# A decoder layer on eight cores: the order of TensorE's small products, and x loaded by halves of its rows

## The chip, the cores and the metric

The kernel runs on all eight cores of one Trainium2 chip, one program on every core, each with its own inputs. No core speaks to another. The time is that of the slowest core, in device microseconds (us), as the median of several executions. The cores of a chip do the same instructions, so what one of them needs longer than the others counts in full.

## The reference

One pre-norm decoder layer over four sequences of 256 tokens with 128 features: causal self-attention with 8 heads of 16 and a small geometric term in the scores, cross-attention with one head over 1601 context rows of 64 features, and a mixture of 8 experts (each token takes two) plus a shared expert, with exact GELU.

```python
def reference(x, ctx_512, ...):
    # _L0_attn_ref
    qkv = (x @ w_qkv).reshape(B, T, 3, H, hd)
    scores = jnp.einsum('bhqd,bhkd->bhqk', q, k) * scale
    scores = jnp.where(causal[None, None], scores, -jnp.inf)
    geo = q_proj[..., :, None] * k_proj[..., None, :]
    scores = scores + head_scales[None, :, None, None] * geo
    out = jnp.einsum('bhqk,bhkd->bqhd', jax.nn.softmax(scores, axis=-1), v).reshape(B, T, C)
    return out @ w_out
...
    x = x + _L0_attn_ref(_layernorm(x), ...)
    x = x + _L0_xattn_ref(_layernorm(x), ctx_512, ctx_512, ...)
    x = x + _L0_ffn_ref(_layernorm(x), ...)
```

## The kernel before

Each core has half of one sequence: 128 "own" tokens, for which it computes the whole layer. It also has the other 128 tokens of that sequence, for which it computes only keys and values. Everything fits in the on-chip memory, so there is no tiling loop over tokens: every engine has one straight list of instructions, written by hand, and waits on named semaphores. The order of the work is that of the code of each engine, and the queues of SyncE (SP) and ScalarE (ACT) issue the loads in the order in which they are written.

The stages that the change touches:

- **Start.** TensorE (PE) runs `WARM_START` products of ones while the loads are under way. VectorE (DVE) takes mean and variance of the own tokens (`x_in`) and of the others (`x_other`), then subtracts the means. Each of its two `bn_stats` waits for its own load, but everything behind them waits for both. GpSimd (POOL) raises the two variances to the power -1/2 (`rstd`). PE transposes the centred tokens to `xcT`.
- **Queries and keys.** `q_raw` is the own tokens times the query weights, `k_bank` all tokens times the key weights. `root` is the transposed `rstd`, which scales keys and queries. ACT copies `q_raw` and `root` out of PSUM, PE multiplies `q_raw` by `geo` (the geometric term), and DVE scales the result to `k` and `q`. The `mask(h)` products put the causal mask into the scores' banks ahead of the scores.
- **Self-attention.** ACT takes the exponentials of the 8 heads in turn (L679), PE transposes them (`turned(n)`, L465), DVE and ACT copy them to `probsT`, and PE sums values over keys (`sum_heads`, L472). In between stand four products of weights alone: `wout_bank` (L494), `w2_bank` (L495) and two of one column each into `b2_bank` (L496, L497).
- **Query of the cross-attention.** The output product (L521, L522), its copy `x2cT`, `wv_bank` (L523), the query product (L526), the transposed `rstd` (L402 into `qx_rstd_bank`) and DVE's `qx_part` (L836) and `qx`, on which the cross-attention's scores wait.

Behind these come the cross-attention over 13 tiles of the context, and nine experts, whose weights were loaded meanwhile. `busy(to, n)` is n products of ones that nobody reads. PSUM has eight banks of 512 columns, and `bank(n, lo, hi)` names columns of one. Matmuls in f32 take two passes each, which is why the profile counts two for one call (a transpose takes one).

Of the kernel before, what the change touches and what calls it, by code (L numbers as in the profile page):

```python
# [22 lines left out]
P = 128  # L23
C = 128
H, D = 8, 16
T = 2 * P
# [33 lines left out]
WARM_KEYS = 3  # L60
WARM_SCORES = 4
WARM_WAIT = 1
WARM_QUERY = 9
WARM_CROSS = 3

# [24 lines left out]
def decoder_half(nc, x_pack, x_rest, key_pack, geo_pack, w_v, cross_pack, ctxT, ctx, ffn_pack, down_b, expert_w, out):  # L90
    with ExitStack() as st:
# [8 lines left out]
        def bank(n, lo=0, hi=BANK):  # L100
            return banks[:, n * BANK + lo:n * BANK + hi]
# [31 lines left out]
        def cf(name):  # L133
            return cross_in[:, c_at[name]]
# [111 lines left out]
        root_bank, q_raw_bank, q_bank, k_bank = bank(4, T, 2 * T), bank(6, 0, P), bank(6, P, 2 * P), bank(7, 0, T)  # L246
# [21 lines left out]
        turned_bank = [bank(0), bank(1), bank(3)]  # L268
        last_bank = [bank(7, 0, T), bank(4, 0, T)]
        heads_bank, rden_bank = bank(6, 0, P), bank(1, 0, P)  # L270

        x1_bank = bank(0, 0, V + 1)
        wout_bank, w2_bank, b2_bank = bank(2, 0, V), bank(2, V, 2 * V), bank(2, 2 * V, 2 * V + 2)
# [3 lines left out]
        wv_bank, x2_bank = bank(1, 2 * P, 2 * P + V), bank(5, 0, V + 1)  # L277
# [25 lines left out]
        def _(sp):  # L303
            sp.dma_start(x_in[:], x_pack).then_inc(x_loaded, 16)
# [85 lines left out]
        def _(pe):  # L390
# [15 lines left out]
            def mask(h):  # L406

                mm(score(h), identb[:], masks[:], start=True, stop=False)  # L408
# [7 lines left out]
            mask(0)  # L416
            pe.wait_ge(key_loaded, 16)
            pe.wait_ge(own_ready, 1)
            mm(q_raw_bank, kf("wq"), xcT[:, 0:P], start=True, stop=True).then_inc(q_raw_filled, 1)  # L419

            pe.wait_ge(rstd_ready, 1)
            turned_column(root_bank[:, 0:P], rstd[:, 0, 0:1])
            turned_column(root_bank[:, P:T], rstd[:, 0, 1:2]).then_inc(root_turned, 1)
# [6 lines left out]
            mask(4)  # L430
            mask(6)
            pe.wait_ge(root_ready, 1)
# [57 lines left out]
            turned(2)  # L490
# [4 lines left out]
            mm(w2_bank, cf("wqT"), cf("wkT_twice_bk"), start=True, stop=True)  # L495
            mm(b2_bank[:, 0:1], cf("wkT_twice_bk")[:, 0:P], cf("bq"), start=True, stop=True)  # L496
            mm(b2_bank[:, 1:2], centre[:, 1:V], cf("bv"), start=True, stop=True).then_inc(weights_filled, 1)  # L497
# [24 lines left out]
            mm(x2c_bank, wout[:, 1:V], oT[:], start=False, stop=True).then_inc(x2c_filled, 1)  # L522
            mm(wv_bank, cf("wvT_twice"), centre[:], start=True, stop=True).then_inc(wv_filled, 1)  # L523
            pe.wait_ge(w2_ready, 1)
# [6 lines left out]
            pe.wait_ge(wv_ready, 1)  # L531
# [113 lines left out]

        @block.scalar
        def _(act):
            a = nc.scalar

            def copy(dst, src, scale=1.0):  # L650
                return a.activation(dst, src, ACT.Copy, scale=scale)  # L651
# [6 lines left out]
            act.dma_start(x_other[:], x_rest).then_inc(other_loaded, 16)  # L658
            act.dma_start(geo_in[:], geo_pack).then_inc(geo_loaded, 16)
            act.wait_ge(x_loaded, 16)  # L660
            copy(masks[:, P:T], xf("seen").to_broadcast([P, P])).then_inc(seen_ready, 1)
            act.wait_ge(xc_turned, 1)
            copy(xcT[:, 0:P], bank(4, 0, P)).then_inc(own_ready, 1)
            act.wait_ge(q_raw_filled, 1)
            copy(q_raw[:], q_raw_bank).then_inc(q_raw_ready, 1)
            act.wait_ge(root_turned, 1)
            copy(root[:], root_bank).then_inc(root_ready, 1)
# [21 lines left out]
            copy(b2[:], b2_bank).then_inc(b2_ready, 1)  # L689
# [3 lines left out]
            copy(wv[:], wv_bank).then_inc(wv_ready, 1)  # L693
            act.wait_ge(qx_filled, 1)
# [53 lines left out]
        def _(dve):  # L748
# [17 lines left out]
            dve.wait_ge(x_loaded, 16)  # L766
            d.bn_stats(bn[:, 0, :], xf("x_own"))
            dve.wait_ge(other_loaded, 16)
# [236 lines left out]
```

## Time and profile before

| | us |
|---|---|
| median of 3 runs | 49.49 |
| the three runs | 54.58, 49.38, 49.49 |
| the profiled execution, its own time | 49.68 |
| span of the slowest core in it (core 1) | 47.8 |
| spans of the eight cores in it | 47.2 to 47.8 |

The span runs from the first to the last instruction of a core. The profiled execution's own time is 1.9 us longer than its longest span. That rest is outside the instructions and the change does not touch it. The profiled execution is 0.2 us above the median of the runs, so a sum made against it is carried over as a difference.

### The profile page before, as it was taken

The numbers are of one execution on the slowest core, as the hardware profiler recorded it, in microseconds if no ns is written. First come the engines' busy times: TensorE is split into PE (matmuls) and PEld (weight loads), VectorE is DVE, ScalarE is ACT, GpSimd is POOL, SyncE is SP. The second block draws the span as 40 slices with busy tenths as digits, with TensorE's granted clock in tenths as the row PEclk, the third lists the DMA queues.
The fourth block names the chain that finished last, engine by engine and source line by source line (L and its number), as shares of the span: only waits on it lengthen the run. The fifth ranks groups of instructions, "written<-read, shape, count | busy, mean of one in ns | idle before, by whom it ended". The sixth has DMA issues, their size and how long they took to land.

```text
span 47.8 us, 1054 instructions; the slowest of 8 cores (47.2 to 47.8 us)
## 1 busy us (share of the span) xinstructions
PE 43.4 (91%) x376; PEld 36.4 (76%) x376; DVE 25.4 (53%) x84; ACT 25.2 (53%) x89; POOL 7.8 (16%) x24
## 2 busy tenths in 40 slices
PE   3999999999999978999999999999999999999400
PEld 3996787569655967475777889999999999999200
DVE  3155525798580224398934312917899453277430
ACT  0670243599728151059748832199999947620000
POOL 1926300000000043023800031390000000000000
PEclk9999999999999999999999999999999999999997
DMA  0587899999999997998994000000000000000001
GB/s 0 112 226 61 256 292 277 332 282 319 298 339 339 363 323 235 299 265 245 350 350 178 41 0 0 7 7 0 0 0 0 0 0 0 0 14 0 0 0 55
DMA packets 2021, 7.01 MB, mean 147 GB/s; under 512 B 352, under 2 KB 1120, under 8 KB 1632
## 3 DMA queue, kind: packets, MB, share of 16 engines
q1 hardware_dynamic: 1728, 6.81, 48.0%
q10 hardware_dynamic: 288, 0.13, 1.0%
q8 instruction: 3, 0.05, 0.4%
q14 instruction: 2, 0.02, 0.1%
HBM read 6.88 MB, written 0.07 MB: 145 GB/s over the span
## 4 chain that ended last, share of the span: by engine, by line
PE 89%; DVE 4%; issue 1%; DVEq 0%
PE banks L606 18%; PE banks L617 17%; PE banks L397 9%; PE banks L465 5%; PE banks L559 5%; PE banks L566 5%; PE banks L472 4%; PE banks L539 4%; PE banks L441 3%; PE banks L408 2%; PE banks L402 2%; PE banks L478 2%; PE banks L419 2%; PE banks L413 1%; PE banks L425 1%
## 5 line engine op out<-in xcount | busy, mean ns | idle before, releaser
L617 PE MATMUL banks<-expert_in,hid 128*128 128x128 f32 x72 | 9.0, 275 | 0.0
L617 PEld LDWEIGHTS banks<-expert_in,hid 128*128 128x128 f32 x72 | 8.5, 192 | 0.0
L744 ACT ACTIVATE hid<-banks,ffn_in 128x128 f32<-128x128 f32 x28 | 7.6, 380 | 1.3 <-PE banks L606 1.3
L606 PE MATMUL banks<-x3T,expert_in 128*128 128x128 f32 x56 | 7.3, 276 | 0.0
L606 PEld LDWEIGHTS banks<-x3T,expert_in 128*128 128x128 f32 x56 | 6.7, 192 | 0.0
L397 PE MATMUL banks<-const-bfloat16-1.0 128*128 128x128 bf16 x51 | 5.4, 275 | 0.8 <-PEq L997 0.8
L397 PEld LDWEIGHTS banks<-const-bfloat16-1.0 128*128 128x128 bf16 x51 | 4.8, 130 | 1.1 <-issue 1.1
L337 POOL TENSOR_TENSOR rstd<-var_eps,minus_half 128x1 f32<-128x1 f32 (+1 forms) x3 | 1.9, 632 | 17.4 <-ACT squares L655 16.3
L917 DVE SCALAR_TENSOR_TENSOR acc<-banks,mix,acc 128x128 f32<-128x128 f32 x8 | 2.8, 351 | 3.2 <-PE banks L617 3.1
L679 ACT ACTIVATE probs<-banks,nmax 128x256 f32<-128x256 f32 x8 | 3.7, 475 | 0.6 <-DVE nmax L803 0.6
L744 ACT ACTIVATE hid<-pre,ffn_in 128x128 f32<-128x128 f32 x8 | 2.4, 388 | 1.3 <-DVE pre L879 1.3
L465 PE MATMUL banks<-ident,probs 128*128 128x128 f32 x16 | 2.8, 287 | 0.0
L913 DVE SCALAR_TENSOR_TENSOR acc<-down_b_in,mix,acc 128x128 f32<-128x128 f32 x7 | 2.5, 352 | 0.2
L559 PE MATMUL banks<-ident,cprobs 128*128 128x128 f32 x13 | 2.5, 294 | 0.0
L813 DVE COPY probsT<-banks 128x512 f32<-128x512 f32 x3 | 2.1, 688 | 0.9 <-PE banks L465 0.9
L700 ACT ACTIVATE cprobs<-banks,step_nmax 128x384 f32<-128x384 f32 x2 | 1.1, 576 | 2.5 <-DVE step_nmax L841 2.5
L566 PE MATMUL banks<-cprobsT,ctx_in 128*64 128x128 f32 x26 | 2.4, 284 | 0.0
L465 PEld LDWEIGHTS banks<-ident,probs 128*128 128x128 f32 x16 | 1.7, 146 | 0.7 <-issue 0.4
L606 PE MATMUL banks<-x3cT,expert_in 128*128 128x128 f32 x16 | 2.2, 281 | 0.0
L651 ACT ACT_TABLE_LOAD x1 | 1.3, 1283 | 1.6 <-PEq L997 1.6
L472 PE MATMUL banks<-probsT,v 128*32 128x128 f32 x32 | 2.1, 279 | 0.0
L606 PEld LDWEIGHTS banks<-x3cT,expert_in 128*128 128x128 f32 x16 | 1.9, 191 | 0.2 <-DVE x3cT L870 0.2
(171 smaller groups left out, 72.7 us busy)
## 6 DMA issues: line engine op xcount, KB each, us to landing
expert_in<-expert_w SPq DMA_DIRECT2D x3, 1536.0 KB, 15.6
down_b_in<-down_b SPq DMA_DIRECT2D x1, 576.0 KB, 17.6
cT<-ctxT SPq DMA_DIRECT2D x1, 448.0 KB, 6.4
ctx_in<-ctx SPq DMA_DIRECT2D x1, 416.0 KB, 7.7
cross_in<-cross_pack SPq DMA_DIRECT2D x1, 257.5 KB, 4.9
key_in<-key_pack SPq DMA_DIRECT2D x1, 129.0 KB, 2.7
x_in<-x_pack SPq DMA_DIRECT2D x1, 64.5 KB, 2.1
geo_in<-geo_pack ACTq DMA_DIRECT2D x1, 64.5 KB, 2.9
```

The costliest lines, as they stand in the source:

```text
L397: last = mm(to, ones, ones, start=True, stop=True)
L465: last = tr(to[:, t * P:(t + 1) * P], probs[:, ORDER[n], t * P:(t + 1) * P], ident[:])
L472: last = mm(heads_bank[rows, :], head_values(t, h), probsT[:, h, t * P:(t + 1) * P], start=(h % 2 == 0 and t == 0), stop=(h % 2 == 1 and t ...
L559: last = tr(bank(to, (i - a) * P, (i - a + 1) * P), cprobs[:, i * P:(i + 1) * P], ident[:])
L566: last = mm(to[half * KD:(half + 1) * KD, :], ctx_in[:, ORDER_KEYS[i], :], cprobsT[:, i, :], start=start and n < 2, stop=stop and n >= len ...
L606: last = mm(bank(e % 4, i * P, (i + 1) * P), up_in(e, i), x3T[:] if e >= RAW else x3cT[:], start=True, stop=True)
L617: last = mm(to, hid[:, e % 4, i, :], down_in(e, i), start=(i == 0), stop=(e < E and i == IT - 1))
L679: a.activation(probs[:, h, :], score(h), ACT.Exp, bias=nmax[:, n:n + 1], accum_out=den1[:, h:h + 1]).then_inc(probs_ready, 1)
L744: a.activation(hid[:, e % 4, i, :], pre[:, e, i, :] if e < RAW else bank(e % 4, i * P, (i + 1) * P), ACT.Gelu, bias=ff("up_b")[:, e * IT + ...
L813: return d.tensor_copy(probsT[:, one:other + 1:other - one, :], turned_bank[n].rearrange("p (a k) -> p a k", a=2))
L913: link(d.scalar_tensor_tensor(out=acc[:], in0=down_b_in[:, e, :], scalar=mix[:, e:e + 1], in1=so_far, op0=ALU.mult, op1=ALU.add))
L917: last = d.scalar_tensor_tensor(out=acc[:], in0=down_bank[e % 3], scalar=mix[:, e:e + 1], in1=acc[:], op0=ALU.mult, op1=ALU.add)
```

## The change

Three things are changed. First, the loads at the start: `x_in` and `x_other` are each cut into two transfers of 64 rows, one on SP's queue and one on ACT's. The two halves of the own tokens stand first, the two halves of the others second, and `key_in` (SP) and `geo_in` (ACT) third. All later loads of SP come one place later.

```diff
         def _(sp):
-            sp.dma_start(x_in[:], x_pack).then_inc(x_loaded, 16)
+            half = P // 2
+            sp.dma_start(x_in[0:half], x_pack[0:half]).then_inc(x_loaded, 16)
+            sp.dma_start(x_other[0:half], x_rest[0:half]).then_inc(other_loaded, 16)
             sp.dma_start(key_in[:], key_pack).then_inc(key_loaded, 16)
...
-            act.dma_start(x_other[:], x_rest).then_inc(other_loaded, 16)
+            half = P // 2
+            act.dma_start(x_in[half:], x_pack[half:]).then_inc(x_loaded, 16)
+            act.dma_start(x_other[half:], x_rest[half:]).then_inc(other_loaded, 16)
             act.dma_start(geo_in[:], geo_pack).then_inc(geo_loaded, 16)
-            act.wait_ge(x_loaded, 16)
+            act.wait_ge(x_loaded, 32)
...
-            dve.wait_ge(x_loaded, 16)
+            dve.wait_ge(x_loaded, 32)
             d.bn_stats(bn[:, 0, :], xf("x_own"))
-            dve.wait_ge(other_loaded, 16)
+            dve.wait_ge(other_loaded, 32)
```

Second, the order on PE and ACT: `root` goes ahead of `q_raw` on both, the wait for `root_ready` goes ahead of `mask(6)`, the two one-column products of `b2` leave the attention and go behind the output product, `turned(2)` goes behind the other two weight products, and ACT's copy of `b2` goes behind that of `wv`. The transposed `rstd` of the cross query then waits for `b2_ready`. Several results move to other PSUM banks with it.

```diff
-        root_bank, q_raw_bank, q_bank, k_bank = bank(4, T, 2 * T), bank(6, 0, P), bank(6, P, 2 * P), bank(7, 0, T)
+        root_bank, q_raw_bank, q_bank, k_bank = bank(3, T, 2 * T), bank(6, 0, P), bank(6, P, 2 * P), bank(7, 0, T)
...
-        turned_bank = [bank(0), bank(1), bank(3)]
+        turned_bank = [bank(0), bank(2), bank(3)]
-        heads_bank, rden_bank = bank(6, 0, P), bank(1, 0, P)
+        heads_bank, rden_bank = bank(6, 0, P), bank(2, 0, P)
-        wout_bank, w2_bank, b2_bank = bank(2, 0, V), bank(2, V, 2 * V), bank(2, 2 * V, 2 * V + 2)
+        wout_bank, w2_bank, b2_bank = bank(1, 0, V), bank(1, V, 2 * V), bank(1, 2 * V, 2 * V + 2)
-        wv_bank, x2_bank = bank(1, 2 * P, 2 * P + V), bank(5, 0, V + 1)
+        wv_bank, x2_bank = bank(1, 3 * P - 1, 4 * P), bank(5, 0, V + 1)
...
-            copy(b2[:], b2_bank).then_inc(b2_ready, 1)
             act.wait_ge(x1_filled, 1)
             sum_squares(1, x1_bank)
             act.wait_ge(wv_filled, 1)
             copy(wv[:], wv_bank).then_inc(wv_ready, 1)
+            copy(b2[:], b2_bank).then_inc(b2_ready, 1)
```

Third, the products of ones: two fewer ahead of the first scores, one fewer behind the odd scores, and nine more at PE's very end.

```diff
-WARM_KEYS = 3
-WARM_SCORES = 4
+WARM_KEYS = 1
+WARM_SCORES = 3
+PAST_BLOCK = 9
...
+            busy(bank(0, 0, P), PAST_BLOCK)
```

PE, from the first mask to the first scores, before (`banks<-ident,rstd` is `root`, the first `banks<-xcT,key_in` is `q_raw`, the second the keys):

```order
4 L408 MATMUL banks<-masks,identb 128x256 [waits seen_ready,causal_ready]
5 L419 MATMUL banks<-xcT,key_in 128x128 [waits own_ready,key_loaded]
6 L402 MATMUL banks<-ident,rstd 128x128 [waits rstd_ready]
7 L402 MATMUL banks<-ident,rstd 128x128
8 L425 MATMUL banks<-xcT,key_in 128x256 [waits other_ready]
9 L408 MATMUL banks<-masks,identb 128x256
10 L429 MATMUL banks<-q_raw,geo 128x128 [waits q_raw_ready,geo_ready]
11 L408 MATMUL banks<-masks,identb 128x256 x2
12 L435 MATMUL banks<-wv_in,xcT 128x128 [waits wv_loaded,root_ready]
13 L435 MATMUL banks<-wv_in,xcT 128x128
14 L397 MATMUL banks<-const-bfloat16-1.0 128x128 x3
15 L441 MATMUL banks<-k,q 128x256 [waits k_ready,q_ready]
```

The same place now:

```order
4 L412 MATMUL banks<-masks,identb 128x256 [waits seen_ready,causal_ready]
5 L406 MATMUL banks<-ident,rstd 128x128 [waits rstd_ready]
6 L406 MATMUL banks<-ident,rstd 128x128
7 L426 MATMUL banks<-xcT,key_in 128x128 [waits own_ready,key_loaded]
8 L428 MATMUL banks<-xcT,key_in 128x256 [waits other_ready]
9 L412 MATMUL banks<-masks,identb 128x256
10 L432 MATMUL banks<-q_raw,geo 128x128 [waits q_raw_ready,geo_ready]
11 L412 MATMUL banks<-masks,identb 128x256
12 L412 MATMUL banks<-masks,identb 128x256 [waits root_ready]
13 L439 MATMUL banks<-wv_in,xcT 128x128 [waits wv_loaded]
14 L439 MATMUL banks<-wv_in,xcT 128x128
15 L401 MATMUL banks<-const-bfloat16-1.0 128x128
```

The two transposes of `rstd` have gone ahead of the query product, and two of the three products of ones ahead of the scores are gone.

PE in the middle of the self-attention, before, from the third head's transposes to the fifth's (`banks<-ident,probs` is one transpose, two make a head):

```order
27 L465 MATMUL banks<-ident,probs 128x128 [waits probs_ready]
28 L465 MATMUL banks<-ident,probs 128x128
29 L494 MATMUL banks<-centre,cross_in 128x129 [waits centre_ready,cross_loaded]
30 L495 MATMUL banks<-cross_in 128x129
31 L496 MATMUL banks<-cross_in 128x1
32 L497 MATMUL banks<-cross_in,centre 128x1
33 L465 MATMUL banks<-ident,probs 128x128 [waits probs_ready]
34 L465 MATMUL banks<-ident,probs 128x128
35 L465 MATMUL banks<-ident,probs 128x128 [waits probs_ready]
36 L465 MATMUL banks<-ident,probs 128x128
37 L472 MATMUL banks<-probsT,v 32x128 [waits even_ready0]
```

The same place now, from the first weight product:

```order
28 L497 MATMUL banks<-centre,cross_in 128x129 [waits centre_ready,cross_loaded]
29 L498 MATMUL banks<-cross_in 128x129
30 L469 MATMUL banks<-ident,probs 128x128 [waits probs_ready]
31 L469 MATMUL banks<-ident,probs 128x128
32 L469 MATMUL banks<-ident,probs 128x128 [waits probs_ready]
33 L469 MATMUL banks<-ident,probs 128x128
34 L469 MATMUL banks<-ident,probs 128x128 [waits probs_ready]
35 L469 MATMUL banks<-ident,probs 128x128
36 L476 MATMUL banks<-probsT,v 32x128 [waits even_ready0]
```

The weight products stand one head earlier, and the two of one column (128x1) are gone from here.

PE behind the output product, before:

```order
53 L521 MATMUL banks<-wout,oT 128x129 [waits oT_ready,wout_ready]
54 L522 MATMUL banks<-oT,wout 128x128
55 L523 MATMUL banks<-centre,cross_in 128x129
56 L526 MATMUL banks<-x2cT,w 128x128 [waits x2cT_ready,w2_ready]
57 L528 MATMUL banks<-cross_in 128x1
58 L397 MATMUL banks<-const-bfloat16-1.0 128x128
59 L402 MATMUL banks<-ident,rstd 128x128 [waits rstd_ready,wv_ready]
```

The same place now, up to the query product:

```order
52 L523 MATMUL banks<-wout,oT 128x129 [waits oT_ready,wout_ready]
53 L524 MATMUL banks<-oT,wout 128x128
54 L527 MATMUL banks<-cross_in 128x1 [waits w2_ready]
55 L528 MATMUL banks<-cross_in,centre 128x1
56 L529 MATMUL banks<-centre,cross_in 128x129
57 L531 MATMUL banks<-x2cT,w 128x128 [waits x2cT_ready]
```

The two one-column products stand here now, ahead of `wv` (`banks<-centre,cross_in`).

## Rows read from the trace of the kernel before

**Rows 1.** Chain that ended last, share of the span by engine (page, part 4)

```profile
PE 89%; DVE 4%; issue 1%; DVEq 0%
```

**Rows 2.** Spans and mean granted TensorE clock of two cores

```profile
core 0: 47.2 us, clock 1.000
core 1: 47.8 us, clock 0.994
```

**Rows 3.** Loads and the store of core 1: size, us from issue to landing

```profile
key_in<-key_pack SPq DMA_DIRECT2D x1, 129.0 KB, 2.7
x_in<-x_pack SPq DMA_DIRECT2D x1, 64.5 KB, 2.1
geo_in<-geo_pack ACTq DMA_DIRECT2D x1, 64.5 KB, 2.9
x_other<-x_rest ACTq DMA_DIRECT2D x1, 64.0 KB, 2.3
...
out<-y SPq DMA_DIRECT2D x1, 64.0 KB, 1.6
```

**Rows 4.** The same view of core 6

```profile
geo_in<-geo_pack ACTq DMA_DIRECT2D x1, 64.5 KB, 4.2
```

**Rows 5.** Timeline of core 1 at the start: start us, us, engine, line, operation

```profile
0.73 0.38 SPq L304 DMA_DIRECT2D x_in<-x_pack  x1
...
0.76 3.47 PE L397 MATMUL banks<-const-bfloat16-1.0 128*128 128x128 bf16 x31 [0.76 <-PEq L997]
...
1.15 0.42 SPq L305 DMA_DIRECT2D key_in<-key_pack  x1
...
2.88 0.29 DVE L767 BATCH_NORM_STATS2 bn<-x_in 128x6 f32<-128x128 f32 x1 [1.52 <-DMA x_in<-x_pack]
...
3.10 0.28 DVE L769 BATCH_NORM_STATS2 bn<-x_other 128x6 f32<-128x128 f32 x1
...
4.01 0.79 POOL L337 TENSOR_TENSOR rstd<-var_eps,minus_half 128x2 f32<-128x2 f32 x1 [1.09 <-DVE var_eps L774]
...
4.68 0.28 ACT L651 ACTIVATE xcT<-banks 128x128 f32<-128x128 f32 x1 [1.44 <-PE banks L413]
```

**Rows 6.** Timeline of core 1, queries and keys

```profile
5.10 0.77 PE L419 MATMUL banks<-xcT,key_in 128*128 128x128 f32 x2
...
5.66 0.63 PE L402 MATMUL banks<-ident,rstd 128*128 128x128 f32 x2
...
6.74 0.39 PE L429 MATMUL banks<-q_raw,geo 128*128 128x128 f32 x2
...
7.89 0.71 PE L441 MATMUL banks<-k,q 32*128 32x256 f32 x8
```

**Rows 7.** The same stretch of core 0

```profile
5.07 0.46 PE L419 MATMUL banks<-xcT,key_in 128*128 128x128 f32 x2
...
7.28 0.71 PE L441 MATMUL banks<-k,q 32*128 32x256 f32 x8
```

**Rows 8.** Chain of core 1 in order of time: start, us, what

```profile
11.51 0.12 PE banks L496 x2
11.63 0.22 PE banks L497 x2
```

**Rows 9.** Timeline of core 1, self-attention

```profile
11.09 0.68 DVE L813 COPY probsT<-banks 128x512 f32<-128x512 f32 x1
...
11.28 0.21 ACT L679 ACTIVATION_READ_ACCUMULATOR probs<-banks,nmax 128x1 f32 x1
...
11.72 0.63 PE L465 MATMUL banks<-ident,probs 128*128 128x128 f32 x4
...
12.28 0.63 PE L472 MATMUL banks<-probsT,v 128*32 128x128 f32 x8
```

**Rows 10.** Timeline of core 1, query of the cross-attention

```profile
16.98 0.28 ACT L651 ACTIVATE wv<-banks 128x129 f32<-128x129 f32 x1
...
17.75 0.29 PE L402 MATMUL banks<-ident,rstd 128*128 128x128 f32 x1
```

More of the change, by code:

```diff
@@ L416, in _ @@
             mask(0)
+            pe.wait_ge(rstd_ready, 1)
+            turned_column(root_bank[:, 0:P], rstd[:, 0, 0:1])
+            turned_column(root_bank[:, P:T], rstd[:, 0, 1:2]).then_inc(root_turned, 1)
             pe.wait_ge(key_loaded, 16)
@@ L419, in _ @@
             mm(q_raw_bank, kf("wq"), xcT[:, 0:P], start=True, stop=True).then_inc(q_raw_filled, 1)
-            pe.wait_ge(rstd_ready, 1)
-            turned_column(root_bank[:, 0:P], rstd[:, 0, 0:1])
-            turned_column(root_bank[:, P:T], rstd[:, 0, 1:2]).then_inc(root_turned, 1)
             pe.wait_ge(other_ready, 1)
@@ L430, in _ @@
             mask(4)
+            pe.wait_ge(root_ready, 1)
             mask(6)
-            pe.wait_ge(root_ready, 1)
             pe.wait_ge(wv_loaded, 16)
@@ L489, in _ @@
             turned(1)
-            turned(2)
             pe.wait_ge(cross_loaded, 16)
@@ L494, in _ @@
             mm(wout_bank, cf("woutT"), centre[:], start=True, stop=True)
-            mm(w2_bank, cf("wqT"), cf("wkT_twice_bk"), start=True, stop=True)
-            mm(b2_bank[:, 0:1], cf("wkT_twice_bk")[:, 0:P], cf("bq"), start=True, stop=True)
-            mm(b2_bank[:, 1:2], centre[:, 1:V], cf("bv"), start=True, stop=True).then_inc(weights_filled, 1)
+            mm(w2_bank, cf("wqT"), cf("wkT_twice_bk"), start=True, stop=True).then_inc(weights_filled, 1)
+            turned(2)
             turned(3)
@@ L522, in _ @@
             mm(x2c_bank, wout[:, 1:V], oT[:], start=False, stop=True).then_inc(x2c_filled, 1)
+            pe.wait_ge(w2_ready, 1)
+            mm(b2_bank[:, 0:1], cf("wkT_twice_bk")[:, 0:P], cf("bq"), start=True, stop=True)
+            mm(b2_bank[:, 1:2], centre[:, 1:V], cf("bv"), start=True, stop=True)
             mm(wv_bank, cf("wvT_twice"), centre[:], start=True, stop=True).then_inc(wv_filled, 1)
-            pe.wait_ge(w2_ready, 1)
             pe.wait_ge(x2cT_ready, 1)
@@ L529, in _ @@
             busy(bank(4, 0, P), WARM_WAIT)
-            pe.wait_ge(wv_ready, 1)
+            pe.wait_ge(b2_ready, 1)
             pe.wait_ge(rstd_ready, 2)
@@ L663, in _ @@
             copy(xcT[:, 0:P], bank(4, 0, P)).then_inc(own_ready, 1)
+            act.wait_ge(root_turned, 1)
+            copy(root[:], root_bank).then_inc(root_ready, 1)
             act.wait_ge(q_raw_filled, 1)
             copy(q_raw[:], q_raw_bank).then_inc(q_raw_ready, 1)
-            act.wait_ge(root_turned, 1)
-            copy(root[:], root_bank).then_inc(root_ready, 1)
             act.wait_ge(v_cleared, 1)
```

## The prediction

> **What bounds the kernel now.** I read the chain that ended last first. PE holds 89% of it, and only 1% is issue [rows 1]. So the time is that of PE's list of products, together with the few places where PE waits for another engine. An edit that moves PE's products earlier is worth something if PE can start them. An edit to a transfer is worth something only if PE or DVE waits for it.
>
> The view by cores comes next. All eight do the same work, and core 1 is slowest with 47.8 us against 47.2 us of core 0 [rows 2]. The timelines tell why. The 31 products of ones ahead of the first real work take 3.47 us, 112 ns each [rows 5], which is the pace of the 1.2 GHz level. The query product takes 0.46 us on core 0 [rows 7] and 0.77 us on core 1 [rows 6], though both start within 0.03 us of each other. Core 0 has reached the 2.4 GHz level by then, core 1 only during the product behind it. At the first scores core 1 is 0.61 us behind (7.89 against 7.28) [rows 6, 7], and the spans end 0.6 us apart. Nothing behind the scores takes any of that back. So the sum is made on core 1, and what is saved early is kept to the end, as long as the cores' clocks rise when they do now.
>
> **The change part by part**, on core 1.
>
> *The loads.* SP's first two issues stand at 0.73 and 1.15 us [rows 5], so a load in second place is issued 0.42 us later. Today `x_in` lands 2.1 us after its issue, at 2.83, and `x_other` lands 2.3 us after its own, at about 3.0 [rows 3]. DVE takes the first at 2.88 and the second at 3.10 [rows 5]. The pitch between these two is 0.22, so the second load is at the edge of being waited for. The halves of `x_in` have less in front of them and can land some 0.2 us sooner. That is worth nothing alone, because everything behind the two `bn_stats` waits for both loads, and PE's products of ones last until 4.23 anyway [rows 5]. What counts is when the halves of `x_other` land, in second place. No row shows a load of 64 rows. From below there is the store of 64 KB at the end, with nothing beside it, 1.6 us [rows 3], which would give 2.75. From above there is `geo_in`, 64.5 KB in second place on ACT's queue, with 2.9 us [rows 3], which would give 4.05; one core has it at 4.2 us [rows 4]. I take 1.9 us, between the store and `x_in` itself, as only 64 KB of other tokens and what is left of `x_in` share the engines then. That gives 3.05 us, the same as now. So this term is 0, with bounds of -0.1 (a gain is cut off by the products of ones) and +1.0.
>
> By the Trainium skill, page "DMA: Bandwidth & Descriptors", section "Issuing engines are not separate DMA queues", DMAs from several issuing engines run on the same 16 engines, and a second issuing engine saves only the issue time. By that rule the two queues bring nothing in transfer, and second place costs its 0.42 us of issue less what the shorter transfer gives back. That is the second rival below.
>
> `key_in` and `geo_in` move to third place, 0.42 to 0.5 us later. `key_in` lands at 1.15 + 2.7 = 3.85 today [rows 3, 5] and would land near 4.3. It is first needed by the query product, at about 5.4 in the new order, so 1 us of cover is left. `geo_in` is needed by DVE's product for `geo`, which has to be done by the `q` product at 6.6. It would land near 4.5, and at 5.8 in the worst core [rows 4], which still leaves about 0.8 us less the 0.34 us or so of that DVE instruction. I cost both at nothing. ACT loads its function table after its issues, 0.5 us later, and its first work is needed only by PE's first mask at 4.6. The rest of SP's list comes 0.5 us later too. The first of it is `wv_in`, needed at 7.1, and the others have several microseconds. Nothing for these either.
>
> *`root` first.* Today PE waits for ACT's copy of the own tokens, which ends at 4.68 + 0.28 = 4.96, and starts `q_raw` at 5.10 [rows 5, 6]: 0.14 us behind it. `rstd` was there at 4.01 + 0.79 = 4.80 [rows 5]. With `root` first PE starts at 4.94 by the same 0.14, and the copy of the own tokens is done while it works. The products are the same, so the key product and all that follows come 0.16 us sooner. The one thing that can be late is `q_raw`, which now stands behind `root` on PE and on ACT. PE would start it two transposes after 4.94, at the slow level 0.21 us each by my estimate (both take 0.63 us with the time in which the last comes out [rows 6]), at 5.36. It is filled 0.77 later, at 6.13, and copied by about 6.44, which lets the `q` product (now 6.74 [rows 6]) start at 6.58. That is also 0.16. **-0.16**. On core 0, where the products run at the fast level, `q_raw`'s copy behind `root`'s takes nearly all of this away again.
>
> *Two products of ones fewer ahead of the scores.* They run at 2.4 GHz there, 0.056 us each, half of the 112 ns above. The scores (7.89 [rows 6]) wait for PE's own list: `q` is ready about 0.86 us after the `q` product starts (0.39 to its end [rows 6], 0.13 to DVE, 0.34 for the scaling), and PE's list takes 1.15 - 0.11 = 1.04 us. So the removal is not turned into a wait. **-0.11**. The one removed behind the odd scores is hidden by ACT's exponentials: 0.
>
> *The middle of the attention.* The two one-column products hold PE for 0.12 + 0.22 = 0.34 us [rows 8]. They stand where PE is late: the transposes of the fourth and fifth head begin at 11.72, the last two of these four at about 11.97, though the fifth exponential was complete at 11.28 + 0.21 = 11.49 [rows 9]. With the weight products gone or earlier, the fifth head's transposes start at 11.49 + 0.14 = 11.63 and not at once, as the exponential now decides. Their second follows 0.16 later, and the sum over keys 0.20 behind that, at 11.99 where it stands at 12.28 [rows 9]. It also waits for DVE's copy, which ends at 11.09 + 0.68 = 11.77 [rows 9], so that holds. **-0.29**, and the rest of the 0.34 is lost to ACT. From there to the output product each step is PE's, and the shift is carried.
>
> *`b2` behind the output product.* The same 0.34 us now stand ahead of `wv`, in the time in which PE waits for DVE's `x2cT`. That hides them from the query product with under 0.1 us to spare. But ACT now copies `wv` and then `b2`, and PE's transposed `rstd` waits for the second. `wv` is filled when it is today, since the 0.29 gained is used up by the 0.34 added, so ACT copies it from 17.0 to 17.26 [rows 10] and is done with the two columns of `b2` near 17.42, by my estimate. With 0.11 for PE's wait the transpose starts at 17.53 instead of 17.75 [rows 10]. So 0.22 of the 0.29 arrives: **+0.07**.
>
> *The nine products at the end* are behind PE's last real one and beside DVE's last steps: 0.
>
> **The sum**: -0.16 - 0.11 - 0.29 + 0.07 = -0.49 us on core 1. Against the profiled execution that is 49.68 - 0.49 = 49.19, and against the median 49.49 - 0.49 = **49.0 us**. The fast cores gain about 0.35 and stay ahead of core 1.
>
> **The rivals.**
>
> 1. *The moved waits eat it.* The exponentials and the new `b2_ready` wait decide more than I count. If ACT's copies come one after the other as late as today, only `root`, the ones and a little of the middle remain, some 0.15 to 0.2 us: 49.3. For it: two of my four terms are already cut by ACT. Against it: PE is plainly behind ACT at 11.72 [rows 9].
>
> 2. *The halves of `x_other` are no quicker than whole loads.* Their 2.1 us from issue (the time of `x_in` [rows 3]) counted from 1.15 give 3.25, and DVE starts on them 0.2 us later than now. Every core shifts by 0.2: 49.2.
>
> 3. *The other side: slower.* The halves of `x_other` behave as today's second loads do, `geo_in` above all: 2.9 us from issue [rows 3] would be 4.05, so everything behind both `bn_stats` comes 1.0 us later. PE would idle from 4.23 on as well. The time is 49.49 - 0.49 + 1.0 = 50.0. It decides from a landing at 3.5 us on, where the delay passes my 0.49. For it: both queues have their loads in this place late today, one core at 4.2 us [rows 4]. Against it: today's second loads share the engines with 128 KB of `x` and 129 KB of `key_in`, those of the change with `x_in`'s rest alone.
>
> 4. *The clock.* If the cores that are late today reach 2.4 GHz as early as core 0, the slowest core loses its 0.6 us too: 48.5. If one is later by 0.5 us, the gain is gone: 49.3 to 49.5.
>
> **How the numbers follow.** My forecast has 0.52, rival 1 0.13, rival 2 0.15, rival 3 0.09, and rival 4 0.05 downwards and 0.06 upwards. The range from 48.7 to 49.6 takes in the forecast with an uncertainty of 0.3 on its terms, rivals 1 and 2 and the clock's upper case, and leaves out rival 3 and the clock's lower case. A measurement of this kernel can tell about 2% from no change, which is 1.0 us. Faster by more than that (under 48.5) needs the clock's lower case on all cores: 0.05. Slower by more (over 50.5) needs rival 3 with a landing worse than 4.5 us: 0.03.
>
> **What the changed profile would show.** Right: both `bn_stats` done by about 3.4, `root`'s transposes before `q_raw`'s with PE busy from about 4.9 on, scores on a core with a late clock near 7.6 instead of 7.9, the sum over keys 0.5 us sooner than now, and the cross query's transpose 0.4 to 0.5 us sooner. Wrong: a `bn_stats` on `x_other` that waits past 3.3, a query product that waits for `key_in`, a gap on PE ahead of the `q` product for `geo_in`, or a transposed `rstd` that starts as late as today. The prediction fails most easily if the clocks of the eight cores rise at other moments than now, since one core decides.

## Result and the profile after

The changed kernel takes 52.71 us (median of 4 runs, 52.68 to 52.78) where the kernel before took 49.67 beside it. The ratio is 1.061, with a 95% interval from 1.056 to 1.066: slower by 6%. The forecast was 49.0, within 48.7 to 49.6. The ratios, here and below, leave out the runs in which the kernel before took 51 us or more, the 54.58 among them.

I read the view by cores first, as before. Core 1 answers to [rows 2], and core 5 is now slightly behind it. The cores have lost 2.0 to 3.6 us.

```profile
core 1: 50.8 us, clock 1.000
...
core 5: 50.9 us, clock 1.000
```

Then the page's part 4, the chain that ended last (of core 5), which answers to [rows 1]:

```profile
PE 80%; DMA 7%; DVE 5%; issue 1%; ACTq 1%; DVEq 0%
PE banks L611 17%; PE banks L622 16%; DMA x_other<-x_rest 7%; PE banks L469 5%; PE banks L564 4%; PE banks L571 4%; PE banks L476 4%; PE banks L445 4%; PE banks L544 3%; PE banks L412 3%; PE banks L406 2%; PE banks L439 2%; PE banks L428 2%; PE banks L482 2%; PE banks L417 1%
```

Before, no DMA stood in that chain. Now 7% of it is the load of `x_other`. The loads of core 1 (size, us from issue to landing) answer to [rows 3]:

```profile
key_in<-key_pack SPq DMA_DIRECT2D x1, 129.0 KB, 3.4
geo_in<-geo_pack ACTq DMA_DIRECT2D x1, 64.5 KB, 3.5
...
x_in<-x_pack SPq DMA_DIRECT2D x1, 32.2 KB, 2.0
x_in<-x_pack ACTq DMA_DIRECT2D x1, 32.2 KB, 2.3
x_other<-x_rest SPq DMA_DIRECT2D x1, 32.0 KB, 2.0
x_other<-x_rest ACTq DMA_DIRECT2D x1, 32.0 KB, 3.6
```

A half of `x_in` takes as long as the whole did. The last half of `x_other` takes 3.6 us (3.3 to 4.1 over the cores), where 2.9 was my upper bound. Both halves of a tensor count on one semaphore, and the view gives the first 16 counts to SP's row and the last to ACT's. So "2.0" and "3.6" say when half of the counts and when all were there, not which queue was late. That is how the Trainium skill has it too, page "DMA: Bandwidth & Descriptors", section "Why a DMA increments its semaphore by 16 and not by 1": the engines of one DMA finish independently, and of two DMAs on one semaphore an intermediate count doesn't tell which bytes have landed. With the halves alone, below, the late row stands under ACT's queue on six cores and under SP's on two.

The timeline of core 1 at the start, beside [rows 5] (start us, us, engine, line, operation):

```profile
0.73 0.55 SPq L307 DMA_DIRECT2D x_in<-x_pack  x1
0.73 0.58 ACTq L666 DMA_DIRECT2D x_in<-x_pack  x1
...
1.33 0.56 SPq L308 DMA_DIRECT2D x_other<-x_rest  x1
1.34 0.72 ACTq L667 DMA_DIRECT2D x_other<-x_rest  x1
...
3.07 0.29 DVE L776 BATCH_NORM_STATS2 bn<-x_in 128x6 f32<-128x128 f32 x1 [1.71 <-DMA x_in<-x_pack]
...
4.95 0.29 DVE L778 BATCH_NORM_STATS2 bn<-x_other 128x6 f32<-128x128 f32 x1 [1.59 <-DMA x_other<-x_rest]
...
5.89 0.79 POOL L341 TENSOR_TENSOR rstd<-var_eps,minus_half 128x2 f32<-128x2 f32 x1 [2.96 <-DVE var_eps L783]
...
6.07 0.45 PE L417 MATMUL banks<-ident,x_ext 128*128 128x128 f32 x1 [1.84 <-DVE x_ext L786]
```

Three things are to be seen. An issue of 64 rows takes 0.55 to 0.72 us, where one of 128 rows took 0.38 and 0.42 [rows 5], so second place now means an issue at 1.33 and not at 1.15. `key_in`, whole and third on SP's queue, holds it for 0.56 us too, so the number of rows is not all of it. DVE waits for `x_other` until 4.95 instead of 3.10. And PE, whose ones end at 4.22, idles for 1.84 us.

Core 7 shows that the first pair isn't safe either. There half of `x_in` is late, and `x_other` lands some 0.3 us behind it:

```profile
4.32 0.29 DVE L776 BATCH_NORM_STATS2 bn<-x_in 128x6 f32<-128x128 f32 x1 [2.96 <-DMA x_in<-x_pack]
4.69 0.29 DVE L778 BATCH_NORM_STATS2 bn<-x_other 128x6 f32<-128x128 f32 x1
```

Then core 1 from the query product on, beside [rows 6]:

```profile
7.21 0.63 PE L426 MATMUL banks<-xcT,key_in 128*128 128x128 f32 x2
...
9.56 1.06 PE L439 MATMUL banks<-wv_in,xcT 128*128 128x128 f32 x4
...
10.66 1.24 PE L445 MATMUL banks<-k,q 32*128 32x256 f32 x8
...
12.37 0.47 ACT L688 ACTIVATE probs<-banks,nmax 128x256 f32<-128x256 f32 x1 [1.02 <-DVE nmax L812]
...
12.52 0.71 PE L445 MATMUL banks<-k,q 32*128 32x256 f32 x8
```

The first scores take 1.24 us, and the second ones 0.71, as both did before [rows 6]. So PE was at the 1.2 GHz level through all of this stage, where before it had left it in the keys' product. Core 5 shows the same, and these two are the slowest. The other six reach 2.4 GHz by the first scores (0.71 to 0.80 us), but only behind the keys' product. The first exponential of the kernel before:

```profile
9.08 0.47 ACT L679 ACTIVATE probs<-banks,nmax 128x256 f32<-128x256 f32 x1 [0.56 <-DVE nmax L803]
```

These rows give the loss of core 1 in two parts. `rstd` starts at 5.89 instead of 4.01: 1.88 us from the load. From there to the first exponential it takes 12.37 - 5.89 = 6.48 us, where before it took 9.08 - 4.01 = 5.07: 1.41 us more, although the order and the ones should have taken some 0.27 away. What follows is 0.3 us shorter than before. 1.88 + 1.41 - 0.3 = 3.0, the difference of the spans (50.8 against 47.8). On core 5, whose clock had risen earlier before, the same sum is 1.90 + 1.99 - 0.3 = 3.6.

### The profile page after: what moved, and what is told of

Its sections match the earlier page's. It is cut to its first block, busy times and chain, and to the rows that moved or that the text cites. A ratio compares the mean times of both kernels' runs of the same rounds, so it can differ in the third digit from the quotient of the medians.

```text
span 50.9 us, 1066 instructions; the slowest of 8 cores (49.4 to 50.9 us)
## 1 busy us (share of the span) xinstructions
PE 45.4 (89%) x382; PEld 37.7 (74%) x382; DVE 25.5 (50%) x84; ACT 25.2 (49%) x89; POOL 7.8 (15%) x24
## 4 chain that ended last, share of the span: by engine, by line
PE 80%; DMA 7%; DVE 5%; issue 1%; ACTq 1%; DVEq 0%
PE banks L611 17%; PE banks L622 16%; DMA x_other<-x_rest 7%; PE banks L469 5%; PE banks L564 4%; PE banks L571 4%; PE banks L476 4%; PE banks L445 4%; PE banks L544 3%; PE banks L412 3%; PE banks L406 2%; PE banks L439 2%; PE banks L428 2%; PE banks L482 2%; PE banks L417 1%
## 5 line engine op out<-in xcount | busy, mean ns | idle before, releaser
L401 PE MATMUL banks<-const-bfloat16-1.0 128*128 128x128 bf16 x57 | 6.1, 272 | 0.8 <-PEq L1006 0.8
L412 PE MATMUL banks<-masks,identb 128*128 128x256 bf16 x8 | 2.2, 364 | 0.0
```

The costliest lines, as they stand in the source:

```text
L401: last = mm(to, ones, ones, start=True, stop=True)
```

## The experiments

### The order alone, and the halves alone

The changed kernel with the loads as they were:

```diff
-            half = P // 2
-            sp.dma_start(x_in[0:half], x_pack[0:half]).then_inc(x_loaded, 16)
-            sp.dma_start(x_other[0:half], x_rest[0:half]).then_inc(other_loaded, 16)
+            sp.dma_start(x_in[:], x_pack).then_inc(x_loaded, 16)
...
-            act.dma_start(x_in[half:], x_pack[half:]).then_inc(x_loaded, 16)
-            act.dma_start(x_other[half:], x_rest[half:]).then_inc(other_loaded, 16)
+            act.dma_start(x_other[:], x_rest).then_inc(other_loaded, 16)
```

> The changed kernel with the loads of the kernel before: x_in whole on SP, x_other whole and first on ACT, key_in and geo_in second. Everything else (the order on PE and ACT, the banks, the products of ones) stays as changed. Theory A (the loads alone cost the time, and the new order gives what was forecast): 0.3 to 0.5 us under the kernel before, bn_stats of the others at 3.1, spans of 46.8 to 47.4 us. Rival B (the new order costs too, by the wait for b2_ready, by banks that two engines now share, or by the nine products at the end): at or above the kernel before, with a wait ahead of the transposed rstd of the cross query that is longer than the 0.2 us of before.

And the kernel before with the opposite of this edit, the halves and nothing else:

> The kernel before with the loads of the change alone: x_in and x_other by halves of their rows on two queues, key_in and geo_in third, and the old order of all else. Theory A: about 3.1 + 0.4 = 3.5 us over the kernel before, bn_stats of the others at 4.7 to 5.4 where it stands at 3.1, and ACT's half of x_other the last to land on every core. Rival B: clearly less than the changed kernel loses, 2.5 us or under, as a part of the loss would lie in the order.

Measured: the order alone 49.12 us, a ratio of 0.990 (0.985 to 0.994), and the halves alone 53.49, 1.078 (1.071 to 1.085). All of the loss is the loads', and the reordering gives a small gain. The halves alone cost 3.8 us where I expected 3.5. With them the second `bn_stats` of core 1 starts at 5.01, much as in the full change. ACT's half was not the last everywhere, as I had expected: on cores 2 and 3 it is SP's.

The order alone has the terms of my sum undisturbed. Its core 1:

```profile
3.89 0.79 POOL L339 TENSOR_TENSOR rstd<-var_eps,minus_half 128x2 f32<-128x2 f32 x1 [0.96 <-DVE var_eps L779]
...
8.46 0.47 ACT L684 ACTIVATE probs<-banks,nmax 128x256 f32<-128x256 f32 x1 [0.45 <-DVE nmax L808]
...
14.60 0.29 DVE L834 TENSOR_TENSOR oT<-banks,rdenT 128x128 f32<-128x128 f32 x1 [1.22 <-PE banks L474]
...
16.82 0.32 PE L404 MATMUL banks<-ident,rstd 128*128 128x128 f32 x1
```

And `oT`, the attention's result, on core 1 of the kernel before:

```profile
15.60 0.29 DVE L829 TENSOR_TENSOR oT<-banks,rdenT 128x128 f32<-128x128 f32 x1 [1.22 <-PE banks L472]
```

From the first exponential to `oT` it takes 14.60 - 8.46 = 6.14 us, before 15.60 - 9.08 = 6.52: 0.38 less, where I had 0.29. From `oT` to the transposed `rstd` it takes 16.82 - 14.60 = 2.22 us, before 17.75 - 15.60 = 2.15: 0.07 more, as forecast. All eight cores show these two, within 0.02 us. Up to the first exponential it is 4.57 us where before it was 5.07, but most of that 0.50 is PE's clock, which rose earlier on this core. Between cores whose clock rose early (4.31 here, 4.49 before) the difference is 0.18.

### How much of it is PE's clock

The changed kernel with 50 products of ones at the start, so that PE works through most of the wait for `x_other`:

```diff
-WARM_START = 31
+WARM_START = 50
```

> The changed kernel with 50 products of ones at the start in place of 31. At 112 ns each while TensorE is at its lower clock they would last until about 6.3 us, and less if it rises meanwhile, so PE does not idle while it waits for the halves of x_other. Theory A splits the loss of 3.1 us in two: 1.6 to 2.3 us of late landing, and the rest because PE idles from 4.23 us on and its clock then stays at the lower level through the work up to the first scores and further. It then gives 50.5 to 51.5 us, with the products of the keys at 0.056 us per 128 columns. Rival C (the clock rises when it rises, whatever PE does before): no faster than the changed kernel, 52.5 to 53 us.

And, with the loads of before (the order alone), 13 in place of 31, so that PE idles although no load is late:

```diff
-WARM_START = 31
+WARM_START = 13
```

> The new order with the loads of before (as in the first experiment), with 13 products of ones at the start in place of 31. They end at about 2.2 us, so PE idles 2 us ahead of the first transposes, as it does in the changed kernel, but the loads come in time. Theory A (idling holds the clock down through the work that follows): 1.3 to 2.3 us over the first experiment, all of it between rstd and the first exponential, which take 4.3 us there and 6.5 us on core 5 of the changed kernel. Rival C (the clock does not depend on what PE did): within 0.3 us of the first experiment.

Measured: 50.90 us with 50 ones (1.024, 1.018 to 1.031), so 1.8 of the 3.0 us come back without any load landing sooner: DVE takes `x_other` at 4.7 to 5.4 us in both. With 13 ones and early loads it is 50.76 (1.023, 1.016 to 1.030), 1.6 us more than with 31. Core 1 with 50 ones:

```profile
5.69 0.79 POOL L341 TENSOR_TENSOR rstd<-var_eps,minus_half 128x2 f32<-128x2 f32 x1 [2.76 <-DVE var_eps L783]
...
6.80 0.39 PE L426 MATMUL banks<-xcT,key_in 128*128 128x128 f32 x2
...
8.81 0.71 PE L445 MATMUL banks<-k,q 32*128 32x256 f32 x8
```

Core 5 with 50 ones:

```profile
6.53 0.30 PE L417 MATMUL banks<-ident,x_ext 128*128 128x128 f32 x1 [1.40 <-DVE x_ext L786]
...
7.46 0.39 PE L426 MATMUL banks<-xcT,key_in 128*128 128x128 f32 x2
```

Core 7 with 13 ones:

```profile
0.76 1.54 PE L399 MATMUL banks<-const-bfloat16-1.0 128*128 128x128 bf16 x13 [0.76 <-PEq L1002]
4.16 0.45 PE L415 MATMUL banks<-ident,x_ext 128*128 128x128 f32 x1 [1.86 <-DVE x_ext L782]
...
8.88 1.20 PE L443 MATMUL banks<-k,q 32*128 32x256 f32 x8
...
10.55 0.71 PE L443 MATMUL banks<-k,q 32*128 32x256 f32 x8
```

With 50 ones PE does the query product at 2.4 GHz on every core (0.39 to 0.42 us for what takes 0.63 in the change), and the stretch from `rstd` to the first exponential takes 4.3 us on all eight. In the change it takes 5.3 to 6.5, and with 13 ones 5.1 to 6.6, although `rstd` starts at 3.9 to 4.0 there. So the level at which PE does its first real work costs some 1.6 to 1.8 us. The late landing costs as much again: 50.90 us with 50 ones against 49.12 for the order alone.

Idle time alone does not decide that level. Core 5 with 50 ones idled for 1.40 us and still did the query product in 0.39. Its 50 ones had taken 4.37 us and not 50 times 0.112 = 5.6, so it had reached 2.4 GHz before it idled. And where each tensor has its own queue (below), core 1 idled for 1.92 us behind 31 ones and started at 2.4 GHz all the same:

```profile
6.14 0.30 PE L417 MATMUL banks<-ident,x_ext 128*128 128x128 f32 x1 [1.92 <-DVE x_ext L786]
...
7.08 0.39 PE L426 MATMUL banks<-xcT,key_in 128*128 128x128 f32 x2
```

In the change PE idled for 1.6 to 2.6 us, and all eight cores did the keys' product at 1.2 GHz (1.06 us). What makes a single core rise early or late in spite of the same list no run here shows.

### What makes the second pair of loads late

Three edits of the changed kernel, one profiled run each. First whole loads, both on SP, `x_other` second and 0.18 us earlier than in the change:

```diff
-            sp.dma_start(x_in[0:half], x_pack[0:half]).then_inc(x_loaded, 16)
-            sp.dma_start(x_other[0:half], x_rest[0:half]).then_inc(other_loaded, 16)
+            sp.dma_start(x_in[:], x_pack).then_inc(x_loaded, 16)
+            sp.dma_start(x_other[:], x_rest).then_inc(other_loaded, 16)
...
-            act.dma_start(x_in[half:], x_pack[half:]).then_inc(x_loaded, 16)
-            act.dma_start(x_other[half:], x_rest[half:]).then_inc(other_loaded, 16)
```

> The changed kernel with whole loads in the same places: SP issues x_in, then x_other, then key_in, each of 128 rows, and ACT only geo_in. If second place on a queue makes the load late, x_other lands at 4.5 us or later here too. If it is the halving (64 rows, and issues of 0.55 us and more instead of 0.4), x_other is issued at 1.15 us and lands at about 3.2 to 3.5, and the time is within 0.5 us of the kernel before. If it is ACT's queue in second place, the same as the halving, as x_other isn't on it.

Second, `key_in`, `geo_in` and all behind them wait until x has landed:

```diff
+            sp.wait_ge(x_loaded, 32)
+            sp.wait_ge(other_loaded, 32)
             sp.dma_start(key_in[:], key_pack).then_inc(key_loaded, 16)
...
+            act.wait_ge(x_loaded, 32)
+            act.wait_ge(other_loaded, 32)
             act.dma_start(geo_in[:], geo_pack).then_inc(geo_loaded, 16)
```

> The changed kernel, but SP issues key_in and ACT geo_in only once all four halves of x have landed, so nothing but x is under way till then. In the changed kernel transfers of single rows take 1.0 to 1.7 us from about 2.7 us on, where 28 ns is usual, and rows of x_other on one queue are among them. Theory D (the loads behind x crowd it): without them both halves of x_other land by 3.5 us on all cores; key_in then lands at about 5.5 to 6, and the time is 50 to 51.5 us. Rival E (the slow stretch is there whatever is in flight, tied to the time since the start or to place on the queue): one half of x_other lands at 4.5 us or later on most cores, as in the changed kernel, and the time is above 52 us.

Third, both halves of `x_in` on SP and both of `x_other` on ACT:

```diff
-            sp.dma_start(x_other[0:half], x_rest[0:half]).then_inc(other_loaded, 16)
+            sp.dma_start(x_in[half:], x_pack[half:]).then_inc(x_loaded, 16)
...
-            act.dma_start(x_in[half:], x_pack[half:]).then_inc(x_loaded, 16)
+            act.dma_start(x_other[0:half], x_rest[0:half]).then_inc(other_loaded, 16)
```

> The changed kernel with both halves of x_in on SP and both halves of x_other on ACT, so halves are kept and the pairing of queues is undone. If halves cost by themselves (an issue of 0.55 us or more instead of 0.4, and a second half that comes in the slow stretch), the second half of each lands late on most cores, x_in at 3.4 us or later, and the time is 52 us or more as in the changed kernel. If what counts is that x_other stands behind x_in, its first half lands at 3.1, its second at 3.4, and the time falls under 51 us.

Measured: 50.98, 53.46 and 52.01 us. A whole `x_other` in second place took 2.0 us on core 0 and 3.1 on core 5. DVE took it at 3.15 to 3.54 us on three cores and at 4.27 to 4.40 on the other five, which neither of my two guesses (4.5 or later, or 3.2 to 3.5) had. So second place is the risk, whole or half, and halves make it worse: in the change DVE took `x_other` at 4.67 to 5.42.

```profile
x_other<-x_rest SPq DMA_DIRECT2D x1, 64.0 KB, 2.0
```

```profile
x_other<-x_rest SPq DMA_DIRECT2D x1, 64.0 KB, 3.1
```

With each tensor on a queue of its own, the second halves of both are late. DVE waits for `x_in` until 4.83 on core 1 (4.54 to 5.00 over the cores), and `x_other` is there with it. So it is neither the one tensor nor ACT's queue.

```profile
4.83 0.29 DVE L776 BATCH_NORM_STATS2 bn<-x_in 128x6 f32<-128x128 f32 x1 [3.47 <-DMA x_in<-x_pack]
5.04 0.28 DVE L778 BATCH_NORM_STATS2 bn<-x_other 128x6 f32<-128x128 f32 x1
```

The run with the others held back tells most. Its windows of core 1 (a stretch, its length, each engine's busy time, PE's clock, and last the share in which the DMA engines worked and GB/s), with all four halves in flight and nothing else:

```profile
2.80:3.20 0.40, 0.40 (x7) 0.40 (x5) 0.27 (x1) 0.00 (x0) 0.13 (x1) 1.00 0.40 110
3.20:4.00 0.80, 0.80 (x10) 0.76 (x8) 0.02 (x1) 0.00 (x0) 0.00 (x0) 1.00 0.00 0
4.00:4.40 0.40, 0.23 (x3) 0.00 (x0) 0.00 (x0) 0.00 (x0) 0.00 (x0) 1.00 0.06 18
```

And the last half of `x_other`:

```profile
x_other<-x_rest ACTq DMA_DIRECT2D x1, 32.0 KB, 3.4
```

Nearly all rows are moved by 3.2 us. Then nothing moves for 0.8 us, and the last few rows come between 4.0 and 4.4. On the other cores one or two of the 256 rows are on record with 1.0 to 1.5 us each, where a row of 512 B usually takes 0.03, and they end at 3.9 to 4.2. So it isn't that other loads keep the engines busy. Neither is it ScalarE's table load, which came at 5.21 here. I had held that second loads are late where they share the engines with other loads, and that the halves would not be. For the halves that is refuted.

### Does the stop belong to a time, or does it follow the first loads?

The changed kernel with all loads issued 1.25 us later:

```diff
+            sp.wait_ge(ident_ready, 1)
             sp.dma_start(x_in[0:half], x_pack[0:half]).then_inc(x_loaded, 16)
...
+            act.wait_ge(ident_ready, 1)
             act.dma_start(x_in[half:], x_pack[half:]).then_inc(x_loaded, 16)
```

> The changed kernel, with one wait more on each of the two queues: the first loads are issued once GpSimd has built the identity matrix, near 2.0 us instead of 0.73, and the second pair of halves near 2.6 instead of 1.33. Everything else is as in the change. The question is whether the stop of one or two DMA engines, which in the run with key_in and geo_in held back ended between 4.05 and 4.2 us on all eight cores, belongs to a time of the execution or comes a fixed while behind the first issues. Theory T (it belongs to the time since the start): rows in flight before 4.2 us are held until 4.2 at most, the second pair flows near 4.1 to 4.4 and its last half lands at 4.6 to 4.9, the same as in the change, and the slowest span stays at 50.5 to 51.5 us. Theory I (it comes behind the issues): everything moves by 1.27 us, the last half lands at 5.8 to 6.2, and the time is 53.9 to 54.5 us.

And the order alone with whole x loads first on their queues, and `key_in` and `geo_in` held back until x has landed:

```diff
+            sp.wait_ge(x_loaded, 16)
+            sp.wait_ge(other_loaded, 16)
             sp.dma_start(key_in[:], key_pack).then_inc(key_loaded, 16)
...
+            act.wait_ge(x_loaded, 16)
+            act.wait_ge(other_loaded, 16)
             act.dma_start(geo_in[:], geo_pack).then_inc(geo_loaded, 16)
```

> The order of the change with the loads of before (x_in whole and first on one queue, x_other whole and first on the other), and key_in and geo_in held back until both have landed, near 3.1 us. So nothing of a core is in flight from about 3.1 to 5 us, and key_in and geo_in are the second loads of their queues. It tells what the stop hangs on, which held the second pair of halves until 4.1 to 4.2 us in the run with the others held back. Theory F (a stop once, some 3.3 us behind the first issues, whatever is in flight): it falls into the empty stretch, and key_in and geo_in take the 2.5 and 2.7 us from issue that they took as third loads when held back. Theory S (it meets the second load of a queue): key_in and geo_in take 3.5 us or more on at least half of the cores and land at 6.6 or later. In both, the first loads land at 2.7 to 3.3. The time is that of the query product's wait for key_in: with F it starts near 5.9, 0.8 us later than in the run with the order alone, 49.9 to 51.5 us with what the clock adds; with S 51 to 53.

Measured: 54.40 us for the late start. The last half of `x_other` lands at 6.1 to 6.9 us over the cores (I had 5.8 to 6.2), where it landed at 4.6 to 5.4 in the change. So the stop moved with the loads and isn't tied to the time since the start. The halves of `x_other` on core 1:

```profile
x_other<-x_rest SPq DMA_DIRECT2D x1, 32.0 KB, 2.0
x_other<-x_rest ACTq DMA_DIRECT2D x1, 32.0 KB, 4.2
```

With only the two whole loads in flight at first (51.09 us), both land by 3.1 on every core, and `key_in` and `geo_in`, which are second on their queues but issued at 2.9 to 3.1, take 2.4 to 2.9 and 2.5 to 3.2 us. None of their rows takes more than 0.8 us. They share the engines with each other, 193 KB together, so sharing doesn't make a second load late either. The time is longer than the order alone's because the query product has to wait for `key_in` (5.81 on core 1 instead of 5.21). Core 1:

```profile
key_in<-key_pack SPq DMA_DIRECT2D x1, 129.0 KB, 2.4
x_in<-x_pack SPq DMA_DIRECT2D x1, 64.5 KB, 2.1
geo_in<-geo_pack ACTq DMA_DIRECT2D x1, 64.5 KB, 2.6
x_other<-x_rest ACTq DMA_DIRECT2D x1, 64.0 KB, 2.3
```

So it isn't second place as such either. What fits all these runs is a stop that comes once and follows the first issues. It ended 3.2 to 3.5 us behind them with nothing else in flight, and single rows of x ended up to 4.4 us behind them in the late start. Only what isn't complete by then has to wait for it. A whole load issued first is complete after 1.9 to 2.6 us on nearly all cores and escapes. The second pair of halves, issued 0.6 us later, has all but a few rows moved in time, and `x_other` needs these few as well. The first loads can be met too: half of `x_in` on core 7 of the change, and whole loads in the last run below, where one core waited for `x_in` until 3.8.

Two things stay open. What holds the rows up in that stretch no run shows. And in the run with the whole loads nothing was in flight when the stop was due, so it doesn't tell the stop from a delay that a load meets when it is issued while the first are still on their way. Against such a delay speak only the few first loads that were late.

### Two versions beyond the order alone

The order alone, with the transposed `rstd` in a bank of its own, so that PE needn't wait for ACT's copy of `b2`:

```diff
-        x2c_bank, qx_bank, qx_rstd_bank = bank(3, 0, P), bank(3, P, 2 * P), bank(1, 0, P)
+        x2c_bank, qx_bank, qx_rstd_bank = bank(3, 0, P), bank(3, P, 2 * P), bank(2, 0, P)
...
-            pe.wait_ge(b2_ready, 1)
```

> The new order with the loads of before, and the transposed rstd of the cross query put into bank 2, so that PE no longer waits for b2_ready ahead of it. The wait was forecast to cost 0.07 us and the first experiment shows 0.10 us between the output's oT and qx_part. If it decides there, this gives 0.05 to 0.12 us under the first experiment, 48.9 to 49.1 us; if POOL's rstd is as late, nothing.

And the same with 35 products of ones in place of 31:

> The order of the change, the loads of before, the transposed rstd in a bank of its own, and 35 products of ones at the start in place of 31, which end near 4.7 us in place of 4.2, still ahead of the first transpose of rstd. If the idle time of TensorE just ahead of its first real work decides when a core reaches 2.4 GHz (theory A), the cores that reached it late in the run with 31 (two of eight, 0.5 to 0.7 us behind) come up with the others: all spans 46.4 to 46.8 us, and a median of 48.7 to 48.9. If it is chance between cores (theory B), one or two cores are still 0.3 to 0.7 us behind, and the median stays at 49.0 to 49.2. If the masks' product waits for the longer row of ones and pushes TensorE's first work back (theory C), every span is longer by 0.1 to 0.3 us: 49.2 to 49.4.

Measured: 49.07 us, 0.988 (0.984 to 0.992), and 49.24, 0.989 (0.986 to 0.992). Both beat the kernel before by about 1%, and neither can be told from the order alone (0.990). In the profiled run of the first, PE's transpose on core 1 starts 0.06 us behind the start of ACT's copy, and in the order alone it starts 0.22 behind it:

```profile
16.38 0.17 ACT L655 ACTIVATE b<-banks 128x2 f32<-128x2 f32 x1
16.44 0.32 PE L404 MATMUL banks<-ident,rstd 128*128 128x128 f32 x1
```

From `oT` to this transpose it takes 2.06 us on all eight cores, and 2.22 in the order alone. So 0.16 us are saved on each core, less than the measured times can tell.

Three cores of the eight reached 2.4 GHz late in the first of the two (spans 47.3, 47.2 and 46.9 against 46.5 to 46.6). With four ones more, five cores did, and two others waited for x (46.6 to 47.5 in all). So four more ones don't bring the cores together, and one late core decides the time. With 50 ones and late loads, above, the clock had risen in time on all eight. As many ones with early loads were not tried.

## Why the prediction was wrong

- **The loads (forecast 0, bounds -0.1 to +1.0).** This is the step that failed. I took 1.9 us from issue for the halves of `x_other`, and measured are 3.6 on core 1 and 3.7 on core 5. The upper row I had, `geo_in` in second place with 2.9 and one core with 4.2 [rows 3, 4], was the right kind of row, and its worst core was the figure to take. I set it aside with the argument that those loads share the engines with 257 KB, and the run with nothing else in flight refutes that. The 4.2 us of [rows 4] look like the same stop: there, too, one row of 516 B is on record with 1.8 us. That is a likeness and not a test. I also left the issue at the 0.42 us pitch of whole loads. It was 0.60. The term that I had at 0 measured +1.9 us.
- **PE's clock during the wait (priced at nothing).** The prediction said that savings hold as long as the clocks rise when they do now, and in the third rival that PE would idle from 4.23 on. It put no price on either. In the change PE does the keys' product at 1.2 GHz on all cores, and on the two slowest the first scores too. That costs 1.8 us by the run with 50 ones, and 1.6 by the run with 13. So the third rival had the late landing with half of its size (1.0 of 1.9 us) and nothing for the clock. It gave 50.0, where landing and clock together give 49.49 - 0.49 + 1.9 + 1.8 = 52.7.
- **The rule of the Trainium skill**, page "DMA: Bandwidth & Descriptors", section "Issuing engines are not separate DMA queues", by which two issuing engines bring nothing in transfer: the trace agrees, as a half of `x_in` takes 2.0 to 2.3 us where the whole took 2.1 [rows 3]. The second rival, worked out from rows beside it, expected 3.25 for the landing of `x_other`. On core 1 it was 4.9, so it fell as well.
- **`key_in` and `geo_in` in third place (nothing).** They landed at 5.3 and 5.6 on core 1, a microsecond later than I wrote. On core 1 nothing waited for them, because everything else was later still. On core 2 DVE waited 0.18 us for `geo_in`. By itself this term was not tested.
- **`root` first and the ones (-0.27).** On cores with an early clock 0.18 was found, and I had said that ACT takes nearly all of `root`'s 0.16 away there.
- **The middle (-0.29) and `b2` (+0.07).** Found: -0.38 and +0.07. Behind the first exponential the change saves 0.3 us in all, which leaves nothing for the nine products at the end, as forecast.
- **The sum of the order (-0.49).** The order alone has a ratio of 0.990, which is -0.5 us of 49.67 (-0.3 to -0.7 by its interval). This part held, though with some luck: the first part gave 0.09 less and the middle 0.09 more than I had. The loads, set at zero, cost several times as much.
- **Rival 1**, the new `b2_ready` wait: PE does wait for it, for 0.16 us, and taking it out moved the time by less than can be measured. **Rival 4**, cores whose clock rises at another moment, did show: `rstd` to first exponential took 5.5 us on core 0 of the change and 6.5 on core 1. But the change made the clock rise later on all of them.

## What to carry to other kernels

When a load is needed early, the place it is issued in counts for more than its size. Issue what the first work needs first on each queue and whole, and take the worst landing that any core shows for that place, not the typical one. If such a load feeds TensorE, ask at which clock TensorE will start when it comes. In this kernel the lower clock cost about as much again as the delay, and 19 more products of ones took that part back.

## What the runs showed of the hardware

- Issuing 64 rows held SP for 0.54 to 0.59 us and ACT for 0.57 to 0.86, where issuing 128 rows took 0.33 to 0.46 with no halves ahead. Behind the halves 128 rows took 0.56 to 0.63 as well (`key_in`, `geo_in`). Half of the rows costs more to issue here, and why isn't shown.
- Near the start the loads met a stop, also with nothing else to move. With the x loads alone it ended 3.2 to 3.5 us behind the first issue, and on seven of eight cores one or two rows of some 512 B took 1.0 to 1.5 us in it. It moved with the issues when these were put off by 1.25 us.
- With 31 products of ones and then 1.6 to 2.6 us of idle time (the change), `rstd` to first exponential took 5.3 to 6.5 us over the eight cores. With 13 ones and 1.8 to 1.9 us it took 5.1 to 6.6. With 31 ones running up to the first real work, or to within 0.5 us of it (the order alone), it took 4.3 to 4.7, and with 50 ones 4.3 on all eight, whether PE then idled for up to 1.40 us or not.
